# Five positions per body in place of six, with a fourth layout bank and a buffer of its own for the row normalised next

## What was changed

A body has 3 gathered and 2 dense positions, 24 steps, 12 for each dense position; so there are 28 bodies and a tail of 2, with 56 dense and 86 gathered positions where there were 46 and 96. A dense position takes 3 chunks (in two steps of each half 2) per step instead of 2, and its layout stands at the end of the sixth step. The layout uses four PSUM banks in place of three; the fourth is half of the scores' space, so the layout waits until the scores there have been read, and the step behind a layout begins with a wait for all of its multiplications. The row of `h` normalised next comes from a buffer of its own, loaded one head ahead, and no longer from the buffer to which the sum is added. A dense position's preparation starts one head later, its loads and orders are moved to suit.

```diff
@@ -687,7 +687,7 @@
 
 
 
-GATHERED, DENSE = 4, 2
+GATHERED, DENSE = 3, 2
 ROUND_POS = GATHERED + DENSE
 ROUNDS = N_POS // ROUND_POS
 TAIL_POS = N_POS - ROUNDS * ROUND_POS
@@ -699,10 +699,10 @@
 
 
 NORM, SECOND_HALF, TOP_A, TOP_B, PAIRS_PHASE, INDEX = range(6)
-PREP_AT, SPLIT_AT = 5, 6
-PLACE_1, PLACE_2 = (2, 3, 5, 6), (3, 5, 6, 8)
-DENSE_PREPARED = {1: (4, 5, 1), 3: (7, 10, 2)}
-DENSE_LOADED = {0: (2, 5), 2: (5, 10)}
+PREP_AT, DENSE_PREP_AT, SPLIT_AT = 5, 1, 6
+PLACE_1, PLACE_2 = (2, 4, 5), (4, 5, 7)
+DENSE_PREPARED = {0: (3, 4, 1), 2: (6, 8, 2)}
+DENSE_LOADED = {1: (4, 8), 2: (7, 9)}
 HALF_HEADS = HEADS // 2
 
 
@@ -716,14 +716,14 @@
 HOT = 4
 ITEMS = P // (2 * HOT)
 
-DOWN_AT = {0: 2, 1: 2, 2: 2, 3: 2, 4: 2, 5: 2, 6: 2, 7: 2}
-UP_AT = {8: 2, 9: 2, 10: 2, 11: 2, 12: 2, 13: 2, 14: 2, 15: 2}
-
-
-
-LAY_AT = [15] * ITEMS
-FIRST_HOT_AT = 13
-WEIGHTS_TAKEN = {0: 0, 2 * HEADS: 1}
+DOWN_AT = {0: 3, 1: 3, 2: 3, 3: 3, 4: 2, 5: 2}
+UP_AT = {6: 3, 7: 3, 8: 3, 9: 3, 10: 2, 11: 2}
+
+
+
+LAY_AT = [11] * ITEMS
+FIRST_HOT_AT = 9
+WEIGHTS_TAKEN = {0: 0, HEADS: 1}
 HOT_BUFS = 3
 
 
@@ -767,6 +767,13 @@
 
         self.side = at // DENSE_STEPS
         self.d = self.r * DENSE + self.side
+
+    def next_prepares(self):
+
+        buf, tail = (self.buf + 1, not self.dense) if self.buf + 1 < GATHERED else (0, self.last)
+        if tail:
+            return buf + 2 < TAIL_POS
+        return not self.last or buf + 2 < GATHERED + TAIL_POS
 
     def prepared_dense(self):
 
@@ -797,9 +804,9 @@
             place = ROUND_POS + to - GATHERED
         if phase <= INDEX and (to < TAIL_POS if not self.dense else not self.last or to < GATHERED + TAIL_POS):
             found.append((self.r * ROUND_POS + place, phase, False) + self.target(ahead))
-        if self.prepared_dense() is not None and head < INDEX:
+        if self.prepared_dense() is not None and DENSE_PREP_AT <= head < DENSE_PREP_AT + INDEX:
             q, pos, _ = self.prepared_dense()
-            found.append((q, head, True, pos, GATHERED, None))
+            found.append((q, head - DENSE_PREP_AT, True, pos, GATHERED, None))
         return found
 
 
@@ -848,7 +855,8 @@
 
         h_in = [ctx.enter_context(nc.semaphore(f"h_in{b}")) for b in range(GATHERED)]
         h_stored = [ctx.enter_context(nc.semaphore(f"h_stored{b}")) for b in range(GATHERED)]
-        dense_in, dense_res_in, dense_stored = new_semaphores(nc, ctx, "h", "dense_in dense_res_in dense_stored")
+        dense_in, dense_res_in, dense_stored, next_in = new_semaphores(
+            nc, ctx, "h", "dense_in dense_res_in dense_stored next_in")
 
         n_rows, n_v, n_ring = HEADS * TOPK * ROW, EXP * P, CHUNK_RING * CHUNK_BLOCKS * P
         assert n_rows + n_v + n_ring <= BIG
@@ -892,6 +900,7 @@
         diag = take(2 * TOPK * P)
 
         dense_h = take(D)
+        next_h = take(D)
         dense_res = take(D)
         e1_no = take(HEADS * TOPK, U32)
         e2_no = take(HEADS * TOPK, U32)
@@ -911,7 +920,8 @@
         up_ps = m.ps[:, 4, 0:D]
         dense_ps = m.ps[:, 5, 0:D]
         work_ps = [m.ps[:, b, :].rearrange("p (n k) -> p n k", k=P) for b in (6, 7, 5)]
-        G_BANKS = 3
+        lay_ps = work_ps + [m.ps[:, 3, :].rearrange("p (n k) -> p n k", k=P)]
+        G_BANKS = len(lay_ps)
         S_CREDIT, ROWS_CREDIT, DIAG_CREDIT, V_CREDIT, SUM_CREDIT = 2, HEADS, 2, G_BANKS, 1
         KEYS_STEPS = 9
 
@@ -1001,6 +1011,11 @@
                         act.wait_ge(dense_stored, w.d * 16)
                     pos = w.r * ROUND_POS + (GATHERED + at // DENSE_STEPS)
                     act.dma_start(dense_res, hmid[:, pos, :]).then_inc(dense_res_in, 16)
+                if head == 7 and w.next_prepares():
+                    for q, phase, is_dense, *_ in w.preparations(5):
+                        if phase == NORM and not is_dense:
+                            act.wait_ge(xn_made, q + 1)
+                    act.dma_start(next_h, hmid[:, w.target(3)[0], :]).then_inc(next_in, 16)
                 if head == 4 and w.loaded_dense() is not None:
                     after, pos = w.loaded_dense()
 
@@ -1068,9 +1083,12 @@
             act.sem_inc(s_taken, S_CREDIT)
             for b in range(GATHERED):
                 load(b, b)
+            act.dma_start(next_h, hmid[:, 2, :]).then_inc(next_in, 16)
             act.dma_start(dense_h, hmid[:, GATHERED, :]).then_inc(dense_in, 16)
             for q, to in enumerate((xT, dense_xT[0], xT)):
                 copy_turned(q, to)
+                if q == 1:
+                    act.dma_start(dense_h, hmid[:, GATHERED + 1, :]).then_inc(dense_in, 16)
                 bias_queries(q, 0)
                 bias_queries(q, 1)
                 if q < 2:
@@ -1134,18 +1152,19 @@
                     if col == BANK_BLOCKS - 1:
                         last.then_inc(s_made, 1)
 
-            def lay_out(w, c):
+            def lay_out(w, c, q):
 
                 pe.wait_ge(hot_scaled, w.d * ITEMS + (c + 1))
                 if c == 0:
                     pe.wait_ge(s_taken, w.d * S_BANKS + (S_BANKS + S_CREDIT))
                 pe.wait_ge(v_done, w.d * (2 * ITEMS) + (2 * c + 2))
-                if c == G_BANKS // 2:
+                if c == 1:
                     pe.wait_ge(dense_read, w.d + 1)
+                    pe.wait_ge(picked, q * 2 + 3)
                 for i in range(HOT):
                     for side in range(2):
                         part = slice(P // 2 * side, P // 2 * (side + 1))
-                        last = pe.matmul(work_ps[(2 * c + side) % G_BANKS][:, i, :],
+                        last = pe.matmul(lay_ps[(2 * c + side) % G_BANKS][:, i, :],
                                          hot1[c % HOT_BUFS][part, i * EXP:(i + 1) * EXP],
                                          hot2[c % HOT_BUFS][part, i * EXP:(i + 1) * EXP], start=True, stop=True)
                         if i == HOT - 1:
@@ -1179,6 +1198,8 @@
                     at = w.buf * HEADS + head
                     w.enter(at)
                     preparations = w.preparations(head)
+                    if items_at(w, 2 * at - 1):
+                        pe.wait_ge(v_done, w.d * (2 * ITEMS) + (2 * ITEMS + V_CREDIT))
                     for q, phase, is_dense, _, b, _ in preparations:
                         if phase == NORM:
                             turn(q, b)
@@ -1190,15 +1211,14 @@
                     if w.dense:
                         for c in share(DOWN_AT, at)[:1]:
                             dense_down(w, c)
-                        for c in items_at(w, 2 * at):
-                            lay_out(w, c)
                     if earlier(w, head, 2):
                         head_sum(*earlier(w, head, 2))
                     if w.dense:
                         for c in share(DOWN_AT, at)[1:]:
                             dense_down(w, c)
                         for c in items_at(w, 2 * at + 1):
-                            lay_out(w, c)
+                            scored_last = [q for q, phase, *_ in preparations if phase == PAIRS_PHASE]
+                            lay_out(w, c, scored_last[0])
                         for c in share(UP_AT, at):
                             dense_up(w, c)
                     for q, phase, is_dense, *_ in preparations:
@@ -1335,7 +1355,7 @@
                     dve.wait_ge(g_made, w.d * (2 * ITEMS) + (n + 1))
                     t = P // 2 * side + c * HOT
                     values = v[:, :, t:t + HOT]
-                    dve.tensor_tensor(values, values, work_ps[n % G_BANKS][:, 0:HOT, :].rearrange("p t b -> p b t"),
+                    dve.tensor_tensor(values, values, lay_ps[n % G_BANKS][:, 0:HOT, :].rearrange("p t b -> p b t"),
                                       ALU.mult).then_inc(v_done, 1)
 
             def items(w, half_step):
@@ -1374,9 +1394,9 @@
                 dve.scalar_tensor_tensor(out=value[:, pair], in0=th[:, pair], scalar=1.0, in1=half_xw[:, pair],
                                          op0=ALU.add, op1=ALU.mult).then_inc(valued, 1)
 
-            def add_sum(tiles, b):
-
-
+            def add_sum(tiles, b, r):
+
+                dve.wait_ge(h_in[b], r * 16 + 16)
                 dve.wait_ge(rows_used, tiles * HEADS + ROWS_CREDIT)
                 dve.tensor_tensor(h_buf[b], h_buf[b], up_ps, ALU.add).then_inc(sum_read, 1)
 
@@ -1399,8 +1419,8 @@
                             if is_dense:
                                 dve.wait_ge(dense_in, w.prepared_dense()[2] * 16 + 16)
                             else:
-                                dve.wait_ge(h_in[b], r * 16 + 16)
-                            normalise(dense_h if is_dense else h_buf[b], pos, b)
+                                dve.wait_ge(next_in, w.tile * 16 + 16)
+                            normalise(dense_h if is_dense else next_h, pos, b)
                     items(w, 2 * at)
                     down(w, head)
                     if earlier(w, head, 1):
@@ -1418,7 +1438,7 @@
                     items(w, 2 * at + 1)
```

(6 more changed lines are left out.)

## What the kernel has to compute

```python
qh = (q_tok @ Wq.T + bq).reshape(-1, H, 2, HALF)              # H = 8 heads
sub_scores = jnp.einsum('nhcf,hcef->nhce', qh, keys)          # two sets of 128 scores per head
s, idx = jax.lax.top_k(sub_scores, K)                         # K = 8
all_scores = (s[:, :, 0, :, None] + s[:, :, 1, None, :]).reshape(-1, H, K * K)
all_idx = (idx[:, :, 0, :, None] * E + idx[:, :, 1, None, :]).reshape(-1, H, K * K)
best_s, best_pos = jax.lax.top_k(all_scores, K)
indices = jnp.take_along_axis(all_idx, best_pos, axis=-1)     # 64 experts per row
x = jnp.einsum('nd,nhkd->nhk', q_tok, w_down[indices])
vals = gelu(x) * softmax(best_s)
out = h + jnp.einsum('nhk,nhkd->nd', vals, w_up[indices])
```

## Baseline

| | kernel before |
|---|---|
| time, median of 3 | 8645.46 us (8645.14 to 8645.91) |
| profiled execution, time / span | 8649.67 us / 8647.9 us |
| TensorE matmul busy | 7037.7 us (81%) |
| VectorE busy | 6317.6 us (73%) |
| ScalarE busy | 4442.4 us (51%) |
| GpSimd busy | 6046.6 us (70%), 5855.3 of it in 6144 gathers |
| mean granted TensorE clock | 0.843 |
| chain of waits | PE 60%, DVE 15%, ACT 8%, issue 7%, POOL 3% |
| DMA | 1730.08 MB, mean 200 GB/s |

### Profiler output for the unedited kernel

How to read it: one execution, slowest core, us unless ns; L and a number is a source line. 1 busy time by engine, 2 the same in 40 slices (tenths; PEclk the granted TensorE clock), 3 DMA queues, 4 the chain that set the end, 5 groups by cost and what they waited for, 6 DMA issues and landing times.

```text
span 8647.9 us, 195572 instructions
## 1 busy us (share of the span) xinstructions
PE 7037.7 (81%) x58801; PEld 6581.2 (76%) x58801; DVE 6317.6 (73%) x32713; ACT 4442.4 (51%) x13578; POOL 6046.6 (70%) x6332
## 2 busy tenths in 40 slices
PE   8876888887888888888888888888888878888864
PEld 8645887887887787788778778778778878877863
DVE  1487777877877877777777777777778778778762
ACT  0243565555555555555555555555655655555542
POOL 0345777777777777777777777777777777777777
PEclk9997887887888888788788888888878878888875
DMA  7424675666666666667667667666656666666753
GB/s 268 181 80 140 219 227 183 216 219 195 203 220 205 196 213 218 187 215 221 188 211 221 197 199 222 207 192 217 219 184 220 219 192 210 219 199 199 226 156 100
DMA packets 597443, 1730.08 MB, mean 200 GB/s; under 512 B 131924, under 2 KB 175576, under 8 KB 596312
## 3 DMA queue, kind: packets, MB, share of 16 engines
q0 software_dynamic: 294912, 805.70, 31.0%
q1 hardware_dynamic: 249408, 877.38, 30.7%
q10 hardware_dynamic: 51992, 33.71, 1.3%
HBM read 1679.04 MB, written 18.61 MB: 196 GB/s over the span
## 4 chain that ended last, share of the span: by engine, by line
PE 60%; DVE 15%; ACT 8%; issue 7%; POOL 3%; ACTq 0%; DVEq 0%; DMA 0%; POOLq 0%
PE ps L1148 17%; PE ps L1172 13%; PE ps L1133 13%; PE ps L1162 11%; DVE big L1338 5%; PE ps L1114 4%; POOL big L949 3%; PE ps L1104 3%; ACT scratch L1039 2%; ACT big L1014 2%; DVE scratch L1243 2%; ACT scratch L966 2%; ACT scratch L1022 2%; DVE big L1359 1%; DVE scratch L1238 1%
## 5 line engine op out<-in xcount | busy, mean ns | idle before, releaser
L949 POOL DMA_INDIRECT big<-in_table,scratch x6144 | 5855.3, 953 | 2107.7 <-issue 1925.8
L1148 PE MATMUL ps<-scratch 64*128 64x128 f32 x11776 | 1460.2, 420 | 671.7 <-DVE big L1338 564.7
L1148 PEld LDWEIGHTS ps<-scratch 64*128 64x128 f32 x11776 | 1271.0, 311 | 856.3 <-issue 767.2
L1039 ACT ACTIVATE scratch<-ident,scratch 128x128 f32<-128x128 f32 x6144 | 1874.0, 391 | 30.3 <-PE ps L1172 12.9
L1359 DVE CUSTOM_DVE_ANT_0 big<-big,scratch 128x128 f32<-128x128 f32 x6144 | 1369.2, 286 | 704.7 <-DMA big<-in_table,scratch 704.7
L1172 PE MATMUL ps<-big,scratch 128*128 128x128 f32 x12288 | 1656.8, 293 | 143.0 <-ACT scratch L1039 120.6
L1133 PE MATMUL ps<-scratch,big 128*128 128x128 f32 x11776 | 1510.0, 283 | 245.3 <-ACT big L1014 160.6
L1172 PEld LDWEIGHTS ps<-big,scratch 128*128 128x128 f32 x12288 | 1574.5, 208 | 166.1 <-ACT scratch L1039 120.7
L1133 PEld LDWEIGHTS ps<-scratch,big 128*128 128x128 f32 x11776 | 1406.8, 196 | 316.6 <-ACT big L1014 204.6
L1022 ACT ACTIVATE scratch<-scratch 128x128 f32<-128x128 f32 x2944 | 929.8, 390 | 1060.5 <-DVE scratch L1325 1060.5
L1338 DVE TENSOR_TENSOR big<-big,ps 128x512 f32<-128x512 f32 x1472 | 945.9, 684 | 662.0 <-PE ps L1148 661.9
(11 more groups left out here) (104 smaller groups left out, 5044.9 us busy)
## 6 DMA issues: line engine op xcount, KB each, us to landing
big<-in_down_t SPq DMA_DIRECT2D x736, 512.0 KB
big<-in_up_t SPq DMA_DIRECT2D x736, 512.0 KB
big<-in_table,scratch POOLq DMA_INDIRECT x6144
big<-in_x_main SPq DMA_DIRECT2D x144, 512.0 KB, 5.1
scratch<-hmid ACTq DMA_DIRECT2D x188, 64.0 KB
out_h<-scratch ACTq DMA_DIRECT2D x142, 64.0 KB
big<-scratch SPq DMA_DIRECT2D x35, 256.0 KB, 2.3
scratch<-big SPq DMA_DIRECT2D x35, 256.0 KB, 2.3
```

The costliest lines, as they stand in the source:

```text
L949: pool.indirect_dma_start(out=rows[:, k, :], out_offset=None, in_=table, in_offset=bass.IndirectOffsetOnAxis(ap=experts[w.buf][:, k:k + 1] ...
L1039: last = nc.scalar.activation(diag[:, i * P:(i + 1) * P], m.ident[:, :], ACT.Copy, scale=value[:, i:i + 1])
L1148: last = pe.matmul(work_ps[(2 * c + side) % G_BANKS][:, i, :], hot1[c % HOT_BUFS][part, i * EXP:(i + 1) * EXP], hot2[c % HOT_BUFS][part, i ...
```

## A guess before measuring

Gathers almost bound the old body; TensorE was to decide the new one: layouts 89, other work 182 and waits 11 make 282 us. 28 such bodies plus two 79 us tail positions came 125 us above before: 8770 us, range 8510 to 9000.

## On the chip

New time over old: 1.0146, so slower.

The kernel after takes 8771.71 us (median of 4 runs, 8765.88 to 8781.32) against 8645.68 us before (8645.14 to 8649.39): a ratio of 1.0146, 95% interval 1.0128 to 1.0164. The predicted time was 8770 us.

What follows compares the result with a forecast made beforehand.

Steps and rivals of the forecast that it cites:

- The gathers' pace is almost the bound before, TensorE the next: Old body of 331 us: gathers take 316 us at GpSimd's pace; TensorE is busy 276 and waits 55.
- At 278 us a body the two kernels are equal, with 79 us for a tail position: Whole kernel: 28 bodies of 278 us and a tail of 2 equal 23 of 331 and a tail of 4.
- The layout shrinks from 46 to 41.5 us, as VectorE needs 40: Each layout: the fourth bank brings 46 us to about 41.5, no lower; VectorE's multiplications and comparisons take 40 us.
- The new wait for all of the layout's multiplications, at the start of the step behind it, gives back 3 us: Head after a layout: waiting for all multiplications costs some 3 us, making each layout 44.5 us, two 89.
- No higher clock in the layout: Layout: TensorE's clock stays at half (0.50), as TensorE still waits for VectorE.
- TensorE's other work falls to 182 us by fewer clock dips: New body outside layouts: TensorE's work is 254 - 63 = 191 us, perhaps 182 with fewer clock dips.
- Of 26 us of waits outside the layouts about 11 are left, as some came from the gathers' pace: New body outside layouts: TensorE's other 26 us of waits fall to about 11, some having come from the gathers' pace.
- The way to a faster kernel that the prediction had named: New body: waits outside layouts nearly vanish and the clock holds; body 270 us, kernel 8430 us; chance of faster 0.30.

## Looking back

### Why the prediction was right, and which of its terms were not

The time was forecast within 2 us, and the mechanism held in the main: in the new body the gathers no longer decide, it lasts 281.3 us, and that is more than the 278 at which 28 bodies and a short tail would have cost what 23 bodies of 330.7 us and a long one did. That it came so close is luck. The layouts were forecast 16 us a body too long and the rest of TensorE's work and waits 16 us too short, and the two errors cancelled; over 28 bodies each is some 450 us, and either alone would have put the time outside the stated range of 8510 to 9000 us.

**The main cause.** The exchange of ten gathered positions for ten dense ones moves the load from GpSimd to TensorE. Between the old body with the fourth bank and the kernel after, TensorE's matmuls go from 6808 to 7441 us of busy time and GpSimd's work from 6038 to 5450. A body of 4 gathered and 2 dense positions with four banks takes 321.6 us, the pace of its 256 gathers, and the whole kernel 8448.7 us. The body of 3 and 2 with the same four banks takes 281.3 us, and with half of its gathers left out it still takes 280.9, so TensorE's order of work decides there: 87% busy, and the rest waits that gathers do not cause. Inside the layouts, some 72 of the 281 us, VectorE sets the pace, with an item each 2.39 us. A position takes 53.6 us on average in the old body with four banks and 56.3 in the new one (55.1 before). The bank by itself brings 196 us (8645 to 8449); the exchange with the moves that belong to it costs 323 (8449 to 8772); together they are the 126 us that were measured. What the separate buffer for the row normalised next is worth was not measured by itself; in the kernel before, TensorE waited for that normalisation for 0.3 us in 6000.

**Part of that cost is one order.** In the new body VectorE builds six one-hot operands right ahead of the normalisation that TensorE needs. The wait is 2.63 us in each of the 43 layout steps from 2000 to 8000 us, and behind 38 of them TensorE's next 16 matmul records take 3.0 to 3.6 instead of 1.95 us. With these operands built one step earlier the kernel took 8596.2 us, 175 less, a little faster than before (ratio 0.9949). That the whole change loses against the kernel before hangs on this order. The exchange alone still loses with the order mended: the kernel is then 147 us slower than the old body with four banks.

Point by point:

- *The gathers' pace is almost the bound before, TensorE the next.* Held. With the bank alone the old body went from 330.7 to 321.6 us and GpSimd no longer waited.
- *At 278 us a body the two kernels are equal, with 79 us for a tail position.* Held in sum: the bodies together cost 293 us more, and the shorter tail gave back 170 where 158 were reckoned.
- *The layout shrinks from 46 to 41.5 us, as VectorE needs 40.* Mis-sized: it shrank to 36.4. Four operations of 0.68 us were added up as 2.72 us an item, but back to back they begin 0.60 us apart, 2.39 us an item.
- *The new wait for all of the layout's multiplications, at the start of the step behind it, gives back 3 us.* Wrong: nothing in the steady state. The first thing in that step is a set of scores that waits 1.23 us for ScalarE to add the bias to the queries, as scores do elsewhere too, and the last multiplication ends within that time (at 4222.7 us, where the scores start at 4224.4). Together the two terms made the layouts 89 us a body in the forecast and 73 in the run.
- *No higher clock in the layout.* Wrong, without a price: it changed between half and full (0.67 in the ten microseconds shown), but the item's pace is VectorE's 2.39 us at either. The Trainium skill, in "TensorE: Matmul & The Clock Gate", Part 1, says that the clock gate has two states, 1.2 and 2.4 GHz, that the lower is the default and that activity releases the other. The trace agrees, with 2.08 us at a granted clock of 0.50 or 1.16 us at 1.00 for the same 16 records.
- *TensorE's other work falls to 182 us by fewer clock dips.* Failed: from 2000 to 8000 us it is 192 us a body (5193 us busy less 1088 in layouts, in 21.3 bodies), as if nothing had been won over the 191 reckoned from before. No row stood behind the 9 us. The waits of 2.63 us and the dips behind them are part of it: with the operands built one step earlier it is 188 (5248 less 1148, in 21.8 bodies). What holds the other 6 us is not shown.
- *Of 26 us of waits outside the layouts about 11 are left, as some came from the gathers' pace.* Mis-sized: 17, of which 5.3 are the new wait for the normalisation, 7.3 that of the scores for ScalarE, and 4.0 the end of the loop. What did go are the waits for ScalarE's gelu and VectorE's choice of keys, 13.7 us a body before and 0.3 after; that they had come from the gathers' pace is not shown. These last two terms, other work and other waits, were 209 us together and not 193, which undid the gain in the layout.

The way to a faster kernel that the prediction had named, a body of 270 us, would have needed waits outside the layouts that nearly vanish. With the one order mended the body took 275.1 us, halfway there.

### What to carry to other kernels

When work is moved from one engine to another, first lift what holds up the receiving engine, then ask which engine decides in each mix: the same fourth bank was worth 196 us where the gathers took over as the bound (46 dense positions) and 507 us where TensorE decided (56). A buffer that takes an engine out of a ring of waits helps most when this engine is slow: here an item took 2.91 us in the ring and 2.39 out of it, at half clock. Measure the loop's pace at both levels of the clock. After a shift of the schedule, look for an operation that the deciding engine waits for and that stands behind work which could be done earlier: here one constant was worth 175 us, more than the whole loss of 126.

### What was not expected of the hardware

- VectorE's operations of 128 x 512 elements last 0.68 us each in the records, but follow one another in 0.60 us (six in 3.65 us); a sum of mean times is 12% too long for a stream of them.
- Behind 38 of 43 waits of 2.63 us TensorE's clock was at half for a while (3.0 to 3.6 us for 16 records that take 1.95). Outside the layouts single waits of 1.23 us, about four in each body, left it alone: where the records ahead of the wait ran at full clock, the 16 behind it took 1.16 us. Inside the layouts, where a wait of 1.23 us stands ahead of one item of 1.16 us after another, the clock fell again after a few items.
- TensorE stands still for up to 4.7 us once in each body, where the loop begins again, with nothing in the trace that it waits for: 85 us in the 21 bodies from 2000 to 8000 us, 73 us in 18 bodies before. It belongs to the jump back: at the same place of the schedule, where the first unrolled body runs into the loop (1033.8 us) and the loop into the last one (8362.2 us), TensorE goes on without a gap. More and shorter bodies pay it more often: five more bodies, by an estimate from the 4.0 us of each, about 20 us.
- The Trainium skill, "PSUM — Partial Sum Buffer", in "PSUM bank collisions raise a hardware error", says that two engines on the same part of a bank at once raise an error, that the hardware does not hold one of them back, and that semaphores should guard PSUM, in the simple version by bank. No run here shows such a collision. The waits that the fourth bank brings, for the scores to be read first and for all multiplications behind it, keep to that rule, and in the steady state of the new body they cost no time that the trace shows.
